# Replanning the TensorE work beside a 511-step scan: context work inside bursts of exps, groups of two, batches in turn

## The chip, the cores and the metric

The kernel runs on the 8 cores of one Trainium2 chip. Two cores share one of the four batches; each computes the outputs of 256 of its 512 tokens (every other token), and there is no communication between cores. Both cores of a pair run the scan over all 512 tokens. The metric is device time in microseconds (us) of the slowest core, median of several runs.

## The reference

Four layers follow each other on x (4 batches x 512 tokens x 128 features), with a context of 154 rows:

```
L0: x += mha(ln(x), ln(ctx))             8 heads of 16
    U = (ln(x) @ W_in.T + b_in) @ Bmat    64 wide
    for t in 0..511:  s = silu(s @ A.T) + U[t];  states[t] = s
    x += states @ Cmat;  x += mean(ctxb) @ W_prog.T + b_prog
L1: x = ln(mha(x, ctx) + x)               16 heads of 8
L2: x += causal self attention (16 heads of 8); x += cross attention to ctx; x += gelu mlp
L3: x += causal attention of ln(x) to ln(ctx), 16 heads of 64
```

The recurrence of L0 is the one part that can't be tiled: step t needs the state of step t-1.

## The kernel before

Tokens are worked in four blocks ("batches" in the program: `b` = 0 to 3) of 128. `make_plan()` writes out one list of steps, and each engine walks through that list and issues its own part of each. The list has three parts: an opening (L0's attention of block 0, projections), the scan, and a tail (L1 of block 3, L2, L3) of nearly 150 us.

**A scan step.** A scan step (`scan`, t = 1 to 511) is one fp32 matmul of 65x1 into `SCAN`, then ScalarE's Silu of the 64 values into `states_and_inputs` (L1248), then the next matmul. Between, TensorE runs filler ("warm") matmuls with zero weights, 512 and 128 columns wide. All the attention work of L0 (blocks 1 to 3), L1 (blocks 0 to 2), L2's self attention (`L2S`) and cross attention (`L2X`) of the first own tile is threaded between scan steps, one item a step. A step with such an item on TensorE has one filler of 256 columns in place of the 512 and 128 (`WARM_LESS`). TensorE works in order, so an item that waits holds back the next scan matmul.

**The items of an attention batch**, in their order:
- `max`: scores for the row maxima, one bank at a time (`max_bank()`; bank 0 alone during the scan). VectorE reduces the bank. `negate` cuts the maxima into three bf16 parts, and `negmaxT` turns them to rows with matmuls of 6 (or 3) output columns, four after each other on the same PSUM rows (L1009), into bank G1; VectorE copies them into the queries (L1412).
- a **burst**: all score units of a batch in one scan step, with ScalarE's Exp on them. Silu and Exp live in different tables, so a burst loads a table at each end. A burst opens with four fillers of 512 columns and has one filler between two scores (`warm_between`).
- `attend` (L1067): probabilities times values, in two kinds. `left` is one 128x128 matmul. `full` is four heads, each an fp32 matmul with 16 (L0: 32) output columns, head j on PSUM rows 32j to 32j+31.
- `weigh`, `attendedT`, `back`: transposition, division, transposition, output projection.

**The order** is set by two lists of items, `main` (chunk after chunk of 128 tokens) and `aside_work` (the context work of L1, L2X and L3; later L2's first tile), with `None` for a pause. Each scan step takes one item from one of the two. A chunk is ready only when the scan has passed its block. `slow_maxima` adds pauses. `JOIN` merges a burst of each list into one.

**The context work** (`context_work`) is key and value projections of the context: `keys(L1)`, `values(L1)`, `keys(L2X)`, `values(L2X)` at steps 2 to 20, then `keys3` (eight fp32 matmuls of 160 columns for L3's keys, each copied by two instructions of VectorE, L1288) from step 130, four steps apart, and `values3` (fp32 of 512 columns twice, 4x256 once) at steps 226, 230 and 234. `keys3`, `negmaxT`, `attendedT` and the projections `project` share the one bank G1; `values`, `weigh`, `back`, `turn` share G0. A write to a bank waits for the copy of the write before it.

**Other engines.** VectorE cuts projected queries and keys into three bf16 parts (`split3`, L1278 to L1282 and L1276), SP stores these to DRAM and loads them back stacked. GpSimd fills constant tiles at the start (L798, L801) and computes the power for layer norms (L847).

The steps at which items stand, t, are those of the plan; in the trace step t begins with the t-th `states_and_inputs<-bank` of ScalarE.

## Time and profile before

| | |
|---|---|
| runs | 520.58, 521.78, 523.38 us; median 521.78 |
| profiled execution: span of the slowest core (core 0) | 519.7 us (its own time is not given apart; the median of the runs lies 2.1 us above this span) |
| spans of the cores | 511.1 to 519.7 us |
| PE / PEld / DVE / ACT / POOL busy | 88% / 49% / 38% / 31% / 5% |
| scan on core 0 | first Silu at 45.8 us, last at 369.95 us |
| granted TensorE clock, mean | 0.97 to 0.98 |

PE's busy share holds the fillers, so it says little about a bound. The rows to read are ScalarE's: each `L1248` row is one scan step, and the idle time in brackets behind it is 0.37 us when nothing held the step up. A longer one is a step that something on TensorE delayed.

### The profile page before, as it was taken

What the parts mean: (1) busy time and instruction counts of PE and PEld (TensorE: products, weight loads), DVE (VectorE), ACT (ScalarE), POOL (GpSimd) and SP (SyncE); (2) the same over time, 40 slices, a digit from 0 to 9 for tenths busy, and PEclk for the clock granted to TensorE, in tenths of its full rate; (3) what the DMA queues carried; (4) which work ended last, traced back from release to release, by engine and by line L of the source; (5) the groups of instructions that cost most, each with busy time, mean ns of one, the idle gap of its engine ahead of it and who ended that gap; (6) DMA issues with size and microseconds to landing.
All of it is one profiled execution on the core that took longest, in us unless ns stands there. A gap on an engine that the chain in (4) does not pass through costs nothing.

```text
span 519.7 us, 9547 instructions; the slowest of 8 cores (511.1 to 519.7 us)
## 1 busy us (share of the span) xinstructions
PE 456.9 (88%) x3765; PEld 256.3 (49%) x3765; DVE 196.3 (38%) x575; ACT 158.9 (31%) x631; POOL 28.2 (5%) x60
## 2 busy tenths in 40 slices
PE   1386799999999999999999999999878878689987
PEld 0143455554545544445545454465445534348776
DVE  2546544022441521241523054403454772532522
ACT  1012123622235322335223623462250024026020
POOL 2108100000000000000000000000000000000000
PEclk9998799999999999999999999999996998989999
DMA  4393410000100020100010020000100100000000
GB/s 111 94 258 120 120 22 0 1 3 1 32 1 1 16 61 1 33 1 1 21 41 1 2 47 16 1 2 1 32 0 2 30 1 1 1 2 1 0 7 6
DMA packets 24388, 14.23 MB, mean 27 GB/s; under 512 B 20786, under 2 KB 23346, under 8 KB 24082
## 3 DMA queue, kind: packets, MB, share of 16 engines
q1 hardware_dynamic: 24056, 12.89, 9.5%
q10 hardware_dynamic: 288, 0.73, 0.5%
q8 instruction: 31, 0.51, 0.4%
q14 instruction: 13, 0.11, 0.1%
HBM read 10.19 MB, written 3.42 MB: 26 GB/s over the span
## 4 chain that ended last, share of the span: by engine, by line
PE 75%; DVE 12%; ACT 5%; issue 4%; DMA 3%; POOL 1%; SPq 0%; DVEq 0%; ACTq 0%; POOLq 0%
PE bank L863 73%; DVE negmax L1457 2%; DMA residual<-in_x 2%; ACT probs L1227 1%; ACT L1248 1%; DVE parts L1276 1%; ACT L1227 1%; PE bank L1098 1%; POOL rstd L847 1%; DMA parts_dram<-parts 1%; PE bank L895 1%; DMA L_queries<-parts_dram 1%; DVE parts L1278 1%; ACT probs_left L1227 1%; DVE projected L1279 1%
## 5 line engine op out<-in xcount | busy, mean ns | idle before, releaser
L863 PE MATMUL bank<-warm_columns,warm_weights 128*128 128x512 bf16 (+2 forms) x997 | 246.5, 313 | 5.4 <-ACT probs L1227 3.2
L863 PEld LDWEIGHTS bank<-states_and_inputs,params 128*65 128x65 f32 x1022 | 101.7, 137 | 125.4 <-ACT states_and_inputs L1248 115.4
L1248 ACT ACTIVATE states_and_inputs<-bank 64x1 f32<-64x1 f32 x511 | 83.9, 164 | 207.6 <-PE bank L863 207.5
L863 PE MATMUL bank<-states_and_inputs,params 128*65 128x1 f32 x1022 | 140.4, 206 | 1.1 <-ACT states_and_inputs L1248 0.9
L863 PEld LDWEIGHTS bank<-warm_columns,warm_weights 128*128 128x128 bf16 x997 | 90.2, 114 | 16.4 <-issue 7.9
L1457 DVE TENSOR_REDUCE negmax<-bank 128x2 f32<-128x320 f32 (+4 forms) x100 | 53.5, 548 | 58.5 <-PE bank L863 58.3
L1227 ACT ACTIVATE probs<-bank 128x512 f32<-128x512 f32 x64 | 37.1, 596 | 27.8 <-PE bank L863 27.3
L847 POOL TENSOR_TENSOR rstd<-rstd 128x1 f32<-128x1 f32 (+2 forms) x19 | 11.3, 592 | 439.3 <-DVE rstd L1321 439.3
L1473 DVE COPY attended<-bank 128x512 f32<-128x512 f32 (+1 forms) x10 | 5.8, 585 | 61.9 <-PE bank L863 61.9
L863 PE MATMUL bank<-L_queries,L_keys 102*128 102x128 bf16 (+4 forms) x224 | 24.2, 253 | 2.9 <-DVE L_queries L1412 1.9
L863 PE MATMUL bank<-L_keys,L_queries 96*128 96x160 bf16 (+2 forms) x96 | 24.9, 333 | 2.1 <-DVE negmax L1457 1.0
L863 PEld LDWEIGHTS bank<-L_queries,L_keys 102*128 102x128 bf16 (+4 forms) x224 | 17.9, 128 | 11.4 <-issue 3.2
L863 PE MATMUL bank<-consts 128*128 128x512 bf16 (+3 forms) x56 | 18.5, 330 | 0.0
L1412 DVE CAST L_queries<-bank 3x512 bf16<-3x512 f32 (+1 forms) x14 | 9.8, 697 | 15.3 <-PE bank L863 15.2
L863 PEld LDWEIGHTS bank<-L_keys,L_queries 96*128 96x128 bf16 (+1 forms) x96 | 11.2, 134 | 8.2 <-DVE negmax L1457 4.9
L1490 DVE RECIPROCAL reciprocals<-bank 128x16 f32<-128x16 f32 (+2 forms) x20 | 4.4, 218 | 26.7 <-PE bank L863 15.1
L1523 DVE TENSOR_TENSOR residual<-bank,residual 128x128 f32<-128x128 f32 (+1 forms) x10 | 3.2, 318 | 27.6 <-PE bank L863 27.6
L863 PE MATMUL bank<-L2S_queries,L2S_keys 102*128 102x128 bf16 x96 | 9.8, 230 | 2.2 <-DVE L2S_queries L1412 1.6
L1473 DVE COPY L_attended<-bank 128x512 f32<-128x512 f32 x2 | 1.4, 692 | 27.1 <-PE bank L863 27.1
L863 PE MATMUL bank<-normedT_own,params 128*128 128x128 f32 x56 | 9.9, 323 | 1.3 <-DVE L_queries L1385 0.7
L863 PE MATMUL bank<-consts,negmax_parts 128*6 128x128 bf16 (+2 forms) x98 | 10.0, 233 | 0.7 <-issue 0.4
L863 PE MATMUL bank<-probs,L_values 128*16 128x128 f32 (+1 forms) x192 | 10.6, 312 | 0.0
(170 smaller groups left out, 421.1 us busy)
## 6 DMA issues: line engine op xcount, KB each, us to landing
params<-in_params SPq DMA_DIRECT2D x1, 2125.0 KB, 16.7
parts_dram<-parts SPq DMA_DIRECT2D x10, 192.0 KB, 2.2
params<-in_params SPq DMA_DIRECT2D x1, 1670.0 KB, 11.1
L2S_keys<-parts_dram SPq DMA_DIRECT2D x8, 96.0 KB
parts_dram<-parts SPq DMA_DIRECT2D x3, 240.0 KB, 3.9
consts<-in_consts SPq DMA_DIRECT2D x1, 672.0 KB, 17.6
parts_dram<-parts SPq DMA_DIRECT2D x1, 576.0 KB, 3.1
L_queries<-parts_dram SPq DMA_DIRECT2D x1, 576.0 KB
```

The lines of the kernel that those rows point to most:

```text
L847: nc.gpsimd.tensor_tensor(RS[0:p, 1, at:at + n], RS[0:p, 0, at:at + n], RS[0:p, 2, at:at + n], ALU.pow).then_inc(rstd_ready, 1)
L863: return nc.tensor.matmul(out, lhsT, rhs, start=start, stop=stop, skip_group_check=True)
L895: ins = nc.tensor.transpose(G0[:, b * C:(b + 1) * C], rows, ident())
L1098: ins = nc.tensor.transpose(G0[:, p * 128:(p + 1) * 128], OS[side][:, p * C:(p + 1) * C], ident())
L1227: nc.scalar.activation(out, SBK[st.u % 2][:, 0:w], ACT.Exp).then_inc(p_ready, 1)
L1248: nc.scalar.activation(ZU[0:S, t:t + 1], SCAN[0:S, t:t + 1], ACT.Silu).then_inc(silu_ready, 1)
L1276: return nc.vector.tensor_copy(again[i], src)
L1278: link(nc.vector.tensor_copy(parts[0], x))
L1279: link(nc.vector.tensor_tensor(rest, x, parts[0], ALU.subtract))
L1412: nc.vector.tensor_copy(*negmax_rows(st)).then_inc(g0_free if st.args[-1] else g1_free, 1)
L1457: nc.vector.tensor_reduce(NMX[:, slot, h0:h0 + n_h], MB[i][:, 0:n_h * n].rearrange("p (h n) -> p h n", h=n_h), AXX, ALU.max, negate=True). ...
L1473: nc.vector.tensor_copy(OS[side][:, 0:n], OB[i][:, 0:n]).then_inc(o_free, 1)
```

## The change

All edits are in the plan, with small parts in the engines' code to carry them out:
- `keys` and `values` of L1 and L2X leave steps 2 to 20 and go into the burst of L0, in place of fillers; the first L0 maximum comes at step 23 and not at 25. `values3` goes into the bursts of L1, blocks 0 and 1. `keys3` starts at step 198, five steps apart or as soon as a step is free.
- A `full` attend of the scan is cut into two items of two heads (`pairs`). A `negmaxT` is cut into two items of two matmuls. The mask matmul of an L2S maximum becomes an item of its own (`mask_max`).
- Each of the L0 blocks 1, 2, 3 goes through products, `back`, layer norm, `u1`, `u2` alone and in turn, where before the products of all three were followed by one `back`, `u1` and `u2` of three blocks.
- The maxima of L1 block 1 and of L2X alternate between two banks, with no pauses.
- A pause is added ahead of `back`. Items that hold nothing for TensorE (`quiet`) can go beside a TensorE item in one scan step.
- What is left of the lists after step 511 (one item, `own_values` of block 2) goes into the tail.

```diff
+    def quiet(item):
+        no_pe.add(item)
+        return item
 ...
-    def max_bank():
-        i = mx_bank[0] = 0 if scanning[0] else 1 - mx_bank[0]
+    def max_bank(both=False):
+        i = mx_bank[0] = 0 if scanning[0] and not both else 1 - mx_bank[0]
 ...
+        if slow:
+            pause = [] if both_banks else [None]
+            return [x for m in range(n) for x in [lambda m=m: one(m)] + ([lambda m=m: mask(m), None] if layer.own_keys else pause)] + \
+                [quiet(lambda: negate(layer, b)), None, None, None, lambda: turned(0, (0, 1)), lambda: turned(0, (2, 3)), None,
+                 lambda: turned(1, (0, 1)), lambda: turned(1, (2, 3)), None, None]
 ...
-        n_parts = layer.packs if kind == "left" else 1
+        n_parts = layer.packs if kind == "left" else 1 + pairs
 ...
+            heads = (0, 1, 2, 3) if not pairs else (0, 1) if part == 0 else (2, 3)
 ...
-    context_work = key_prep(L1, "dve") + value_prep(L1) + [later("operand", L3)] + key_prep(L2X, "dve") + \
-        value_prep(L2X) + [lambda t=t: keys3(t) for t in range(E3 // 128)] + [later("left3")] + \
-        [lambda part=part: values3(part) for part in range(3)]
+    context_work = [lambda t=t: keys3(t) for t in range(E3 // 128)] + [later("left3")]
 ...
-        return [x for unit in layer.units(b) for x in attend(layer, b, unit)] + [None] + attended(layer, b) + \
-            [back(layer, b, 1), None]
+        return [x for unit in layer.units(b) for x in attend(layer, b, unit, True)] + [None] + attended(layer, b) + \
+            [None, back(layer, b, 1), None]
 ...
-    first = PAUSE + [None] * 8 + [x for b in range(1, NB) for x in slow_maxima(L0, b)] + \
-        [burst(*[(L0, b) for b in range(1, NB)])] + \
-        [x for b in range(1, NB) for x in products(L0, b)[:-2]] + [back(L0, 1, rest), None] + state_input(1, rest)
+    first = PAUSE + [None] * 6 + [x for b in range(1, NB) for x in slow_maxima(L0, b)] + \
+        [burst(*[(L0, b) for b in range(1, NB)], before=[values_1],
+               between=[warm_between, values_1_left, warm_between, keys_1, warm_between, values_2x, keys_2x],
+               after=[values_2x_left, operand_3])] + \
+        [x for b in range(1, NB) for x in products(L0, b) + state_input(b, 1)]
+    wide_values = [dict(before=[lambda: values3(0)], after=[lambda: values3(1)]), dict(before=[lambda: values3(2)])]
 ...
-    aside_work = [(2 + 3 * i if i < 7 else 130 + 4 * (i - 7) + (60 if i > 10 else 0), item)
-                  for i, item in enumerate(context_work)]
+    aside_work = [(198 + 5 * i, item) for i, item in enumerate(context_work)]
 ...
-    beside, now = [item for item in mlp(0) + wide(0) if item], 22
+    beside, now = remaining + [item for item in mlp(0) + wide(0) if item], 22 + len(remaining)
```

**TensorE, products of L1 block 0** (`bank4` holds the weighted values, `bank5` the scan, `bank2` the fillers). Before, a full unit of four heads a step:

```order
L863 MATMUL bank5<-states_and_inputs,params_1 65x1
L863 MATMUL bank2<-warm_columns,warm_weights 128x256
L863 MATMUL bank4<-probs,L1_values 16x128 x4
L863 MATMUL bank5<-states_and_inputs,params_1 65x1
L863 MATMUL bank2<-warm_columns,warm_weights 128x256
L863 MATMUL bank4<-probs,L1_values 16x128 x4
```

Now the same place has two heads a step:

```order
L885 MATMUL bank5<-states_and_inputs,params_1 65x1
L885 MATMUL bank2<-warm_columns,warm_weights 128x256
L885 MATMUL bank4<-probs,L1_values 16x128 x2
L885 MATMUL bank5<-states_and_inputs,params_1 65x1
L885 MATMUL bank2<-warm_columns,warm_weights 128x256
L885 MATMUL bank4<-probs,L1_values 16x128 x2
```

Four of these steps become eight for each L1 block.

**TensorE, right behind those products, now** (steps 212 to 218; `bank7` is G1, `bank6` is G0). Before, this place had no `ctx_operand_3` row, and the `attended` row stood behind two pauses:

```order
L885 MATMUL bank4<-probs,L1_values 16x128 x2
L885 MATMUL bank5<-states_and_inputs,params_1 65x1
L885 MATMUL bank2<-warm_columns,warm_weights 128x256
L885 MATMUL bank7<-ctx_operand_3,params_3 128x160
L885 MATMUL bank5<-states_and_inputs,params_1 65x1
L885 MATMUL bank2<-warm_columns,warm_weights 128x256
L885 MATMUL bank7<-ctx_operand_3,params_3 128x160
L885 MATMUL bank5<-states_and_inputs,params_1 65x1
L885 MATMUL bank2<-warm_columns,warm_weights 128x256
L1128 MATMUL bank6<-params_0,attended 128x128 x4
```

Two `keys3` (`ctx_operand_3`) have moved in ahead of `weigh` (`params_0,attended`), in neighbouring steps; a third stands between `weigh` and `attendedT`, a fourth behind `attendedT`.

**TensorE, the end of the scan.** Before:

```order
L863 MATMUL bank<-states_and_inputs,params 65x1
L863 MATMUL bank<-warm_columns,warm_weights 128x512
L863 MATMUL bank<-warm_columns,warm_weights 128x128
L863 MATMUL bank<-params,states_and_inputs 128x128
L863 MATMUL bank<-params,probs_mean 128x128
```

Now:

```order
L885 MATMUL bank<-normedT,params 128x128
L885 MATMUL bank<-states_and_inputs,params 65x1
L885 MATMUL bank<-warm_columns,warm_weights 128x256
L885 MATMUL bank<-params,normedT 128x128
L885 MATMUL bank<-params,states_and_inputs 128x128
L885 MATMUL bank<-params,probs_mean 128x128
```

The key projection of L2S block 2 (`normedT,params`) and its `own_values` (`params,normedT`) stand directly ahead of `state_out` of block 3 (`params,states_and_inputs`); before they stood nine steps earlier.

## Rows read from the trace of the kernel before

**Rows 1.** The cores' view: span and mean granted clock.
```profile
core 5: 516.3 us, clock 0.970
```

**Rows 2.** Core 0: stretch, its us, ScalarE busy us (Silus), granted clock, DMA.
```profile
196.17:206.79 10.62, 3.28 (x20) 1.00 0.00 0
164.84:167.56 2.72, 0.66 (x4) 1.00 0.03 6
45.76:64.26 18.50, 3.62 (x22) 0.81 0.39 104
112.40:124.62 12.22, 3.29 (x20) 1.00 0.01 3
188.90:196.17 7.27, 1.81 (x11) 1.00 0.01 2
266.45:278.93 12.48, 3.62 (x22) 1.00 0.01 1
```

**Rows 3.** Timeline of core 0, start of the scan (start us, us; idle before).
```profile
51.19 3.18 DVE L1276 COPY parts<-parts 128x320 bf16<-128x320 bf16 x1
...
53.16 0.64 SPq L761 DMA_DIRECT2D L_queries<-parts_dram  x1
...
55.24 0.34 PE L863 MATMUL bank<-params,context 128*32 128x32 f32 x8 [5.43 <-DVE L_values L1433]
```

**Rows 4.** Core 5, the same columns, two stretches.
```profile
44.77:58.02 13.25, 3.62 (x22) 0.84 0.39 109
...
297.90:301.20 3.30, 0.82 (x5) 0.54 0.24 54
```

**Rows 5.** Timeline of core 0, opening of the burst of L1 block 0.
```profile
157.98 0.41 PE L863 MATMUL bank<-L_queries,L_keys 102*64 102x128 bf16 x8
...
158.68 0.60 ACT L1227 ACTIVATE probs_left<-bank 128x512 f32<-128x512 f32 x1
```

**Rows 6.** Timeline of core 0, the two negmaxT of L1 block 0.
```profile
154.25 0.39 PE L863 MATMUL bank<-consts,negmax_parts 128*6 128x128 bf16 x4
...
154.88 0.17 ACT L1248 ACTIVATE states_and_inputs<-bank 64x1 f32<-64x1 f32 x1 [0.49 <-PE bank L863]
...
155.93 0.70 DVE L1412 CAST L_queries<-bank 6x512 bf16<-6x512 f32 x1 [0.57 <-PE bank L863]
156.14 0.16 ACT L1248 ACTIVATE states_and_inputs<-bank 64x1 f32<-64x1 f32 x1 [0.57 <-PE bank L863]
```

**Rows 7.** Timeline of core 0, a full unit of four heads of L1.
```profile
164.91 0.41 PE L863 MATMUL bank<-probs,L_values 128*16 128x128 f32 x8
165.25 0.19 PEld L863 LDWEIGHTS bank<-states_and_inputs,params 128*65 128x65 f32 x2 [0.21 <-ACT states_and_inputs L1248]
```

**Rows 8.** TensorE's groups by form (busy us, mean ns of one).
```profile
L863 PE MATMUL bank<-probs,L_values 128*16 128x128 f32 x128 | 7.0, 309 | 0.0
```

**Rows 9.** Timeline of core 0, a left unit: one head pack.
```profile
163.22 0.38 PE L863 MATMUL bank<-probs_left,L_values_left 128*128 128x128 f32 x2
```

**Rows 10.** Timeline of core 0, a keys3 that waits for G1.
```profile
135.70 0.77 DVE L1288 TENSOR_SCALAR L_keys<-bank,params 64x160 f32<-64x160 f32 x2
...
136.62 0.51 PE L863 MATMUL bank<-ctx_operand,params 128*128 128x160 f32 x2 [0.53 <-DVE L_keys L1288]
...
137.23 0.16 ACT L1248 ACTIVATE states_and_inputs<-bank 64x1 f32<-64x1 f32 x1 [1.06 <-PE bank L863]
```

**Rows 11.** Timeline of core 0, the copy ahead of weigh; the step behind back of L2S.
```profile
167.43 0.69 DVE L1473 COPY attended<-bank 128x512 f32<-128x512 f32 x1 [10.80 <-PE bank L863]
...
303.30 0.16 ACT L1248 ACTIVATE states_and_inputs<-bank 64x1 f32<-64x1 f32 x1 [1.01 <-PE bank L863]
```

**Rows 12.** Timeline of core 0, key projection of L2S block 1 and its own_values.
```profile
253.10 0.16 ACT L1248 ACTIVATE states_and_inputs<-bank 64x1 f32<-64x1 f32 x1 [0.37 <-PE bank L863]
...
255.08 0.28 DVE L1426 COPY L2S_values<-bank 128x128 f32<-128x128 f32 x1
...
255.47 0.52 PEld L863 LDWEIGHTS bank<-selection,normed 128*128 128x128 f32 x4 [0.35 <-issue]
```

More of the change, by code:

```diff
@@ L129 @@
 EARLY = 3
-PE_KINDS = set("turn project keys own_turn own_rows own_values keys3 values values3 state_out max negmaxT score attend "
+PE_KINDS = set("turn project keys own_turn own_rows own_values keys3 values values3 state_out max mask_max negmaxT score attend "
                "attendedT weigh back u1 u2".split())
@@ L304, in one @@
                 stacked = (loaded, first, 0) if m == 0 else ([], 0, second if m == len(layer.max_banks(b)) // 2 else 0)
[L305 to L310 removed]
+            masks, pairs = slow and layer.own_keys, slow and both_banks
+            add("max", layer, b, m, stacked, *max_bank(pairs), o_last[2],
+                needs["batch", layer.name, b] % SLOTS, not masks, mx=int(not masks), ba=int(m == 0))
@@ L311, in turned, with mask @@
+            if masks:
+                needs["masked", b, m] = plan[-1].args[4]
+        def mask(m):
+            add("mask_max", layer, b, m, needs["masked", b, m], needs["batch", layer.name, b] % SLOTS, mx=1)
+        def turned(half, groups):
+            g0, last = int(half and not scanning[0]), int(groups[-1] == 3)
             add("negmaxT", layer, b, half, needs["batch", layer.name, b] % SLOTS, needs["nm", layer.name, b],
-                "dve" if g0 else by, g0, g0=g0, g1=1 - g0)
+                "dve" if g0 else by, g0, groups, g0=g0 * last, g1=(1 - g0) * last)
@@ L318, in slow_maxima @@
+        return [lambda m=m: one(m) for m in range(n)] + [lambda: negate(layer, b), None, None] + \
+            [lambda half=half: turned(half, (0, 1, 2, 3)) for half in range(1 if layer.wide else 2)]
     def slow_maxima(layer, b):
-        n, items = len(layer.max_banks(b)), maxima(layer, b)
-        pause = [None] * 2 if layer.own_keys else [nothing] if (layer, b) in ((L1, NB - 2), (L2X, 0)) else [None]
-        return [x for item in items[:n] for x in [item] + pause] + items[n:n + 1] + [None] + items[n + 1:-1] + [None] + \
-            items[-1:] + [None, None]
+        both = layer is L2X or layer is L1 and b == 1
@@ L348, in step @@
             last = part == n_parts - 1 and (kind == "full" or unit == units[-1])
-            opens = part == 0 and (kind == "full" if layer.wide else unit == units[0])
+            opens = (part == 0 or kind == "full") and (kind == "full" if layer.wide else unit == units[0])
+            heads = (0, 1, 2, 3) if not pairs else (0, 1) if part == 0 else (2, 3)
             closes = last and (layer.wide or unit == units[-1])
@@ L352, in step @@
             i = o_bank(layer, b, p)
-            add("attend", layer, b, unit, part, at, left, opens, i, o_last[i], values, last, a=int(last))
+            add("attend", layer, b, unit, part, at, left, opens, i, o_last[i], values, last,
+                heads, a=int(last))
             if last and kind == "full":
@@ L516, in make_plan @@
     scanning[0] = False
-    assert not any(main) and not any(item for _, item in aside_work)
+    remaining = [item for item in main if item]
+    assert not any(item for _, item in aside_work)
     def mlp(i):
@@ L985, in _ @@
                 elif k == "max":
-                    layer, b, m, (loads, g0, g1), i, free, attended, _ = st.args
+                    layer, b, m, (loads, g0, g1), i, free, attended, _, whole = st.args
                     h0, n_h = layer.max_banks(b)[m]
@@ L1003, in _ @@
                                  all_keys(layer, h0 + h, together, n))
-                    if layer.masked(b):
+                    if layer.masked(b) and whole:
                         w = min(n, SPAN)
@@ L1022, in _ @@
                         n = 3 * layer.per_tile
-                        for j in range(4):
+                        for j in groups:
                             g = 4 * half + j
                             ins = mm(bank[STACK:STACK + n, j * C:(j + 1) * C], NM3[:, slot, n * g:n * (g + 1)], K("identb"))
-                    ins.then_inc(full, 1)
+                    if groups[-1] == 3:
+                        ins.then_inc(full, 1)
                 elif k == "score":
@@ L1067, in _ @@
                 elif k == "attend":
-                    layer, b, (kind, p, kb), part, at, left, opens, i, free, values, last = st.args
+                    layer, b, (kind, p, kb), part, at, left, opens, i, free, values, last, heads = st.args
                     if part == 0:
@@ L1082, in _ @@
                             mm(OB[i][:, 0:4 * w], PL[:, left.args[-1], p * C:(p + 1) * C], VL[layer][:, p, :])
-                        for j in range(4):
+                        for j in heads:
                             probs = PR[:, at.args[-1], j * C:(j + 1) * C]
```

99 lines of the change are left out of this document (54 added, 45 removed).

## The prediction

> **What bounds the kernel now.** I read the cores' view first, then ScalarE's rows of the scan. All eight cores run the same program, and the time is that of the slowest: core 0 in this execution, 519.7 us, while core 5 needed 516.3 [rows 1]. The scan fills 45.8 to 369.95 us. Twenty plain steps take 10.62 us, so the floor is 0.531 us a step [rows 2] (first row). The 511 steps would take 271 us at that floor and take 324; most of the rest is in five bursts of exps, which keep their scores and their table loads, and some 19 us, the terms below, in steps that an item on TensorE held up. The change works on those 19 us. An item is free if the next scan matmul can still start on time; the test for each item is when TensorE is done with it, seen from the Silu of its step.
>
> No item is free by being small. What counts is where it stands in TensorE's order, and which copy it waits for. There are always 511 steps, so work that is spread over more of them costs nothing by that alone.
>
> **The start (a).** At steps 2 to 20 of core 0, 22 steps take 18.50 us [rows 2] (third row), 6.8 over 22 x 0.531. A copy of VectorE took 3.18 us in the key split there, and `values(L1)` waited 5.43 us behind it [rows 3]; the clock was then granted at half for some steps (mean 0.81). The change takes all of this out of the place. What must still arrive is the load of the L0 queries, which the first maximum at step 23 needs; it was issued at 53.16 us [rows 3], and the step begins at 45.8 + 22 x 0.531 = 57.5, 4.3 us later: I take 0 (bounds 0 and 1). But the metric is a maximum. On core 5 the same 22 steps took 13.25 us [rows 4] (first row), 1.6 over the floor, of which I leave 1.0 for the clock: a mean of 0.84 is half clock for a third of the stretch, it was low before the scan began, and that stays. Core 0 gains 6.8 and would end at 512.9 by this term; core 5 gains 0.6 and ends at 515.7. So the slowest core gains 519.7 - 515.7 = **4.0** (bounds 0.6, if core 5 is the slowest of every execution, and 6.8, if core 0 is).
>
> **L0 in turn (b).** The 20 steps around `back`, `u1` and `u2` of three blocks take 12.22 us, 1.6 over the floor [rows 2] (fourth row). For one block each is a 128-column fp32 matmul, as in steps at the floor. **Gain 1.6.**
>
> **`values3` (c).** Its three steps cost 7.27 - 11 x 0.531 = 1.4 [rows 2] (fifth row). In a burst the one after the scores is covered by the last exps and the table load. Those ahead of the scores replace a filler: 512 columns of fp32 take some 0.64 us longer than one, and the scores were done at 158.39 where the exp began at 158.68 [rows 5], 0.29 of cover: 0.35 shown, and about 0.1 for the 4x256. **Gain 0.9.** The context work in the burst of L0 is as long as the fillers but for two places of 0.1: **loss 0.2** (bounds 0 and 1, if a score waits there for VectorE's key split).
>
> **Masks (d).** 22 steps with eight masked maxima take 12.48, 0.8 over [rows 2] (sixth row). A 512-column matmul alone fits. **Gain 0.8.**
>
> **`negmaxT` (e).** Here four matmuls run after each other: 0.39 us in all [rows 6]. The two steps of a batch wait 0.49 and 0.57 instead of 0.37, 0.32 a batch, 2.6 for eight. With two matmuls a step the group ends 0.11 earlier, and nearly all of that goes: I leave 0.02 a step and 0.03 for the copy of 0.70 us that the second half waits for, 0.9. In one place, step 456, L1's first half stands directly behind L2X's second, whose copy it needs: 0.5. **Gain 1.2.**
>
> **The products (f).** This is the term on which the forecast turns. A full unit of four heads makes a step of 2.72 / 4 = 0.68 us [rows 2] (second row), 0.15 over the floor; 29 such steps cost 4.4. Does half the heads take half the time? The eight matmuls (each fp32 matmul is two) take 0.41 us together [rows 7] and 0.309 each [rows 8]: all 128 of this form are 39 us of durations in 7.0 us of busy time. A left unit, which has two in place of eight, takes 0.38 [rows 9]. So four heads run beside each other on their four column groups, and the next scan load starts 0.34 after the group began whether it has four or two. Two heads leave it at about 0.33. The change then pays 0.14 in 59 steps, 8.2, where it paid 4.4. **Loss 3.8** (bounds: loss 4.5, if a half costs what a whole does; gain 4.4, if a half fits under the floor as `negmaxT` does).
>
> The Trainium skill has a rule that speaks against this part. TensorEngine Tiling (Array Packing), section Key Properties, says that different tiles can run their loads and matmuls in parallel and that a change of tiling mode drains TensorE. By it a half has the same streaming time and pays the drain once more; this sum goes by the rows and comes out the same way.
>
> **`keys3` (g).** Before, the eight cost 0.7 (one waited: 1.06 in place of 0.37 [rows 10]) and a projection behind the first 0.1. All G1 items wait for the copy of the one before, and two copies of keys take 0.77; an item that starts s after the Silu of its step lets the next Silu come s + 0.61 later (136.62 to 137.23 [rows 10]). Now `keys3(0)` at step 198 stands directly behind a `negmaxT` whose copy takes 0.70 [rows 6]: the copy ends 1.03 after that Silu, the step starts at 0.55, so 0.59 of wait and 0.67 of loss. Steps 213 to 220 hold `keys3`, `keys3`, `weigh`, `keys3`, `attendedT`, `keys3`, `back`. VectorE first copies the products (0.69 [rows 11]). Following each copy in turn: the second `keys3` loses 1.0, the third 0.3, `attendedT` 0.7, the fourth `keys3` 0.5 and `back` 0.2. In sum 3.4 against 0.8. **Loss 2.5** (bounds 1 and 4).
>
> **The pause ahead of `back` (h).** L2S's `back` waited 1.01 [rows 11], 0.64 over, for VectorE behind a split. It now comes a step later; 0.1 is left. **Gain 0.5.**
>
> **The end (i).** `own_values` is now behind step 511 and ahead of `state_out` of block 3, and the split of L2S's keys is one step before it. The same pair at 253.10 had its copy from 255.08 to 255.36, and TensorE went on at 255.47 [rows 12]: 2.37 after the Silu of the projection. `state_out` would have come 0.75 after it. It opens the tail, so nothing covers it: **loss 1.6** (bounds 1 and 2.4).
>
> **The clock (k).** On core 5 five steps took 3.30 us, 0.13 each over the floor, at a mean granted clock of 0.54 of full, half being 1.2 GHz [rows 4] (second row); this was behind the products of L2S and two long waits. The waits of (g) are of that kind. I take one such stretch more on the slowest core: **loss 0.7** (bounds 0 and 7, below).
>
> **Sum.** Gains 4.0 + 1.6 + 0.9 + 0.8 + 1.2 + 0.5 = 9.0. Losses 0.2 + 3.8 + 2.5 + 1.6 + 0.7 = 8.8. The profiled span of 519.7 goes to 519.5. The median of the runs is 2.1 over that span, and what lies around it doesn't change: **521.5 us**. Runs of this kernel spread by 0.3% about their median, and about 0.5% (2.6 us) is what a measurement can tell from no change.
>
> **The rivals.**
> - *Halves fit under the floor.* If the time of a group goes by its count of instructions, (f) is a gain of 4.4 and not a loss of 3.8: 521.5 - 8.2 = 513.3. The last bank's `negmaxT` behaves so. Against it: 39 us of durations in 7.0 us busy. The Trainium skill's page TensorE: Matmul & The Clock Gate, section "Wait — 56ns, not 53.3ns?", has about 62 ns of sequencer time for each matmul when hardware decode is off; eight would then be 0.50 us of issue, and four 0.25, which would be this rival. The trace's 0.34 from group to next load for eight doesn't fit that. Chance 0.14.
> - *Core 0 is always the slowest*, as its copy at the start meets GpSimd's fills longest. Then (a) counts 6.7: 518.8 us. For it: the long stall and the longest span are on one core. Against: on core 5 the same steps lost 1.6 and on core 0 6.8 in one execution, so the stall hangs on how that copy meets GpSimd's fills, and may fall on any core. Chance 0.16.
> - *The clock falls in the long runs of halves.* TensorE then streams at 1.2 GHz, a plain step costs 0.13 more and a half, whose two passes take twice as long, up to 0.4. L2S has 16 halves in a row, L2X and L1 block 2 have 16, L1's blocks 0 and 1 8 each, L0 three times 4. If half of the 60 are hit, 30 steps x 0.23 = 7: 528.5 us, slower than before. It decides from about 12 steps on. For it: the stretch on core 5. Against: eight whole units in a row kept the full clock on core 0, and halves have no less streaming in a microsecond. Chance 0.10.
>
> **How the numbers follow.** The forecast has 0.60. Its own range is 519.0 to 524.5. To leave out no more than 2 in 10, the range goes down to the first rival and up to a mild case of the third: 513.0 to 526.0. Faster than 519.2: 0.14 of the first rival, 0.11 of the second, 0.06 of the forecast: 0.31. Slower than 524.4: 0.09 of the third and 0.04 of the forecast: 0.13. The rest, 0.56, lies within 0.5%.
>
> **What would show it.** In the new profile: 22 plain steps at 0.531 at the start of every core; steps with two heads at 0.66 to 0.67, not 0.53; `keys3` at steps 198 and 214 with ScalarE idle by 1.0 to 1.4; `negmaxT` steps near 0.55; `own_values` copied 2 us after the last projection, and `state_out` behind it. I am wrong in the main if half a unit takes a step of 0.53, or if the clock is at half through the products.

## The result

The change makes the kernel slower: 530.67 us median (530.53 to 533.94, 4 runs) against 521.47 us (520.58 to 523.38, 4 runs), a ratio of 1.0176 (95% interval 1.0134 to 1.0219). The forecast was 521.5 us with a range of 513.0 to 526.0, most of the chance on no difference.

The cores' view of the changed kernel (span, mean granted clock), which answers to [rows 1]:

```profile
core 0: 525.8 us, clock 0.955
core 1: 526.6 us, clock 0.951
core 2: 524.2 us, clock 0.964
core 3: 526.2 us, clock 0.955
core 4: 523.2 us, clock 0.958
core 5: 528.5 us, clock 0.948
core 6: 527.8 us, clock 0.951
core 7: 528.5 us, clock 0.952
```

Every core is longer, and every clock is lower than the 0.97 to 0.98 of before. So the loss isn't one core's accident. The stretches view of core 0 (start:end us, its length, busy us of the engines; behind POOL the granted clock, the DMA share and GB/s), steps 1 to 22, 205 to 212, 213 to 220, 221 to 228:

```profile
44.37:56.91 12.54, 12.54 (x90) 6.21 (x89) 2.91 (x7) 3.61 (x22) 7.82 (x15) 0.83 0.31 94
169.76:175.10 5.34, 5.34 (x58) 2.73 (x58) 0.20 (x1) 1.32 (x9) 0.00 (x0) 1.00 0.00 0
175.10:182.89 7.79, 5.34 (x41) 4.02 (x41) 4.47 (x13) 1.31 (x9) 0.00 (x0) 0.92 0.01 2
182.89:188.69 5.80, 5.80 (x35) 4.02 (x34) 3.58 (x13) 1.31 (x9) 1.10 (x2) 0.52 0.00 0
```

Four things are to be seen. The start takes 12.54 us where it took 18.50 ([rows 2], third row). Eight steps of two heads take 5.34, so 0.667 each. The eight steps with the crowded `keys3` take 7.79 where the floor is 4.25, and PE is busy for 5.34 of them. And the eight steps behind them have nothing heavy in them, yet take 5.80 in place of 4.25: the clock is at half (0.52).

The same kind of row for core 5, the longest, steps 447 to 462, ahead of the joined burst: before first, then now.

```profile
321.17:330.31 9.14, 9.12 (x77) 4.62 (x76) 4.72 (x11) 2.63 (x16) 0.00 (x0) 1.00 0.01 2
```

```profile
326.33:338.30 11.97, 11.23 (x73) 5.91 (x73) 5.35 (x15) 2.63 (x17) 0.00 (x0) 0.63 0.00 0
```

Here 2.8 us are lost; before, the clock was full (1.00) in this place.

**Where 11.0 us went.** The slowest core hides what happens, as it is another one each time (of 60 further runs of the kernel before, core 0 is the slowest in 8, every other core in 5 to 9), so I add up the profiled execution over the cores. Their mean span goes from 515.4 to 526.4. That is more than in the mean of all runs, where it goes from some 516.5 to 524.3: the profiled execution of the changed kernel has the lowest mean clock of its four (0.954; the others 0.956 to 0.964), so the share of the clock in the table is larger than in a usual run. To part waits from the clock I take for each step the shortest of its eight times (one on each core): that is the step without bad luck. What a core has over it is the clock, and chance. A step that is slow at the lower clock on all eight cores stays in the shortest time; 460 to 463 are such steps.

| part of the span (us) | before | now | |
|---|---|---|---|
| up to the first Silu, mean of the cores | 44.3 | 44.7 | +0.4 |
| steps 1 to 22, mean | 15.0 | 11.9 | -3.1 |
| steps 23 to 510, sum of the shortest | 305.1 | 310.2 | +5.1 |
| the same steps, what the mean has over it | 1.1 | 6.5 | +5.4 |
| the tail, mean | 149.9 | 153.0 | +3.1 |

The fourth row goes with the clock, which is granted at half or in full: the scan ran at half clock (behind step 22) for 0.9 us in the mean of the cores before, and for 21.3 us now (16.6 in a second profiled execution, e5). These stretches lie at the same places on most cores: steps 198 to 200 on four, 219 to 228 on five, 354 to 362 on seven, and from 445, 450 or 459 to 463 on all eight.

The term-by-term account of the third row stands further down; first the experiments, as they say what causes what.

### The profile page after: what moved, and what is told of

Read it like the earlier page. It is cut to its first block, busy times and chain, and to the rows that moved or that the text cites. A ratio compares the mean times of both kernels' runs of the same rounds, so it can differ in the third digit from the quotient of the medians.

```text
span 528.5 us, 9490 instructions; the slowest of 8 cores (523.2 to 528.5 us)
## 1 busy us (share of the span) xinstructions
PE 467.8 (89%) x3713; PEld 263.9 (50%) x3713; DVE 194.9 (37%) x587; ACT 159.0 (30%) x631; POOL 28.9 (5%) x62
## 4 chain that ended last, share of the span: by engine, by line
PE 80%; DVE 10%; issue 3%; ACT 3%; DMA 2%; POOL 1%; DVEq 0%; SPq 0%; ACTq 0%; POOLq 0%
PE bank L885 77%; DVE negmax L1488 2%; DMA residual<-in_x 2%; ACT L1278 1%; ACT probs L1257 1%; PE bank L1128 1%; POOL rstd L869 1%; PE bank L917 1%; PE bank L1143 1%; DVE attended L1504 1%; DVE stats L1346 1%; DVE normed L1360 1%; DVE L_keys L1318 0%; DVE L_queries L1442 0%; DVE L_attendedT L1572 0%
## 5 line engine op out<-in xcount | busy, mean ns | idle before, releaser
L885 PE MATMUL bank<-warm_columns,warm_weights 128*128 128x512 bf16 (+2 forms) x937 | 241.0, 318 | 5.2 <-issue 2.7
L885 PEld LDWEIGHTS bank<-states_and_inputs,params 128*65 128x65 f32 x1022 | 105.6, 141 | 119.4 <-ACT states_and_inputs L1278 108.6
L885 PE MATMUL bank<-states_and_inputs,params 128*65 128x1 f32 x1022 | 142.6, 209 | 1.0 <-ACT states_and_inputs L1278 0.6
L885 PEld LDWEIGHTS bank<-warm_columns,warm_weights 128*128 128x128 bf16 x937 | 89.9, 117 | 17.5 <-issue 10.6
L885 PE MATMUL bank<-probs,L_values 128*16 128x128 f32 (+1 forms) x192 | 17.3, 297 | 0.1
L885 PE MATMUL bank<-consts,negmax_parts 128*6 128x128 bf16 (+2 forms) x98 | 13.4, 244 | 0.6 <-DVE L2X_queries L1442 0.3
L885 PE MATMUL bank<-probs,L2S_values 128*16 128x128 f32 x192 | 13.2, 293 | 0.3
L885 PE MATMUL bank<-L2S_keys,L2S_queries 96*128 96x512 bf16 x24 | 10.2, 430 | 3.0 <-issue 1.7
L1554 DVE TENSOR_TENSOR residual<-bank,residual 128x128 f32<-128x128 f32 x12 | 3.5, 292 | 23.2 <-PE bank L885 23.2
```

Of the source, the lines that this page charges most:

```text
L885: return nc.tensor.matmul(out, lhsT, rhs, start=start, stop=stop, skip_group_check=True)
```

## The experiments

Beside the median and the ratio to the kernel before I give the mean of all cores' spans over all runs, which scatters less than that of the slowest: 516.4 to 516.8 for the kernel before, 524.3 for the changed one.

**e1: full units whole, in the same steps.**

```diff
+    def whole_then_idle(items):
+        return [x for item in items for x in [item, lambda: None]]
...
-        return [x for unit in layer.units(b) for x in attend(layer, b, unit, True)] + [None] + attended(layer, b) + \
+        return [x for unit in layer.units(b) for x in (whole_then_idle(attend(layer, b, unit)) if unit[0] == "full" else attend(layer, b, unit))] + [None] + attended(layer, b) + \
```

> The changed kernel with its full units whole again: four heads in the step where the first half stood, and nothing but the fillers in the step of the second half, so that every other item keeps its step. Theory A (a half costs what a whole does, 0.14 us over the floor; the clock falls behind waits, not because of the halves): the 58 steps of halves cost 8.1 us over the floor now; 30 of them go back to 0.53, so the scan is 3.8 to 4.1 us shorter on every core, the low stretches of the clock at steps 199, 220, 354 and 449 stay, and the time goes from 530.7 to about 526.7. Theory B (the clock falls because of the halves): the low stretches go too and the time is 522 or less. Theory C (time goes by the count of instructions): no change.

527.38 us, ratio 1.0125 (1.0094 to 1.0155); mean of all cores 519.6. Steps 205 to 212 on core 2, in the stretches view:

```profile
169.95:174.80 4.85, 4.85 (x62) 2.42 (x62) 0.69 (x1) 1.32 (x8) 0.00 (x0) 1.00 0.01 3
```

Four steps of 0.68 and four of 0.53 take 4.85; eight of halves took 5.34. The shortest times of all product steps sum to 4.4 us over the floor in place of 8.1: 3.7 back. This is as theory A has it, and theory C (count of instructions) is out. Two of the places with a low clock stayed: somewhere in 198 to 230 on six cores, and from 447 to 459 on to 463 on seven. So the halves aren't what lowers the clock there, and theory B is out, too. One thing went that the edit doesn't touch: the step of the first L2S maximum took 0.71 us in the mean of the cores in place of 2.16. With it went the low clock at 354, on all eight cores, which theory A had as staying.

**e2: `keys3` apart.**

```diff
-    aside_work = [(198 + 5 * i, item) for i, item in enumerate(context_work)]
+    aside_work = list(zip((160, 164, 168, 236, 240, 244, 248, 252, 254), context_work))
```

> The changed kernel with the eight keys3 at steps 160, 164, 168, 236, 240, 244, 248, 252, where no other item stands near; all else in its step. Theory A: the waits at steps 198 and 213 to 220 go (3.0 to 3.5 us over the floor at full clock), and with them the low clock at steps 198 to 200 and 219 to 228 (1.5 to 2.8 and 1.7 to 1.9 us on the cores that had it): about 525.5 us. Theory B (the clock falls because of the halves): only the waits go, and steps 220 to 228 stay at 0.67: about 527.5 us.

523.20 us, ratio 1.0036 (1.0006 to 1.0066); mean of all cores 518.2. More than expected: with this one line the time is 7.5 us shorter (6.1 in the mean of the cores). A part of that, 0.9 in the mean, is a wait that the line doesn't touch, see below. Steps 213 to 228 on core 5:

```profile
174.68:183.28 8.60, 8.60 (x69) 4.52 (x68) 3.96 (x15) 2.63 (x17) 1.10 (x2) 1.00 0.00 0
```

They took 13.6 on core 0 of the changed kernel (7.79 + 5.80, above). The clock is full; no core has a low stretch between 198 and 228. In the shortest times 3.8 us of waits went (`keys3` 2.6, `attendedT` 0.8, `back` 0.4). The step of the first L2S maximum fell to 1.29, again without being touched, and the low clock at 357 to 362 is left on three cores.

**e3: the maxima of L2S eight steps later, on two banks.**

```diff
-            return [x for m in range(n) for x in [lambda m=m: one(m)] + ([lambda m=m: mask(m), None] if layer.own_keys else pause)] + \
+            return [x for m in range(n) for x in [lambda m=m: one(m)] + ([lambda m=m: mask(m)] if layer.own_keys else []) + pause] + \
...
-        both = layer is L2X or layer is L1 and b == 1
+        both = layer is not L0 and not (layer is L1 and b in (0, 2))
...
-    tile = PAUSE + slow_maxima(L2S, 0) + [burst((L2S, 0))] + products(L2S, 0) + front(L2X, 0, 1, "dve") + \
+    tile = PAUSE + [None] * 8 + slow_maxima(L2S, 0) + [burst((L2S, 0))] + products(L2S, 0) + front(L2X, 0, 1, "dve") + \
```

> The changed kernel with the maxima of L2S at steps 362 to 377 on two banks, in place of 354 to 376 on one: the first comes 8 steps (4.2 us) later, what follows keeps its step. Theory A: the first maximum waits for the load of the queries (1.25 us at least, 1.95 on core 5), and the clock falls behind that wait. Both go: 1.3 to 1.9 of wait and 0.6 to 0.8 of clock, 2.0 to 2.9 us in all, about 528.2 us; masked maxima on two banks cost nothing new. Theory B (the clock falls at this point for another reason, such as the mask matmuls): steps 362 to 370 are at 0.67 to 0.78 and only 1.3 to 1.9 is gained: 529 us.

529.23 us, ratio 1.0146 (1.0115 to 1.0177); mean of all cores 523.5, 0.8 less. In the time that is less than expected, and inside the interval of no change. In the trace the wait is gone, no core has the clock low between 354 and 377, and the profiled mean is 1.8 us shorter; but core 0 then fell at 431, and lost 4.2 us up to 459. The trace shows the mechanism. The time shows no gain, and that the next drop of the clock took it back is argued from core 0 alone.

**e4: the kernel before, with the context work in the burst of L0 alone.**

```diff
+        [burst(*[(L0, b) for b in range(1, NB)], before=[values_1],
+               between=[warm_between, values_1_left, warm_between, keys_1, warm_between, values_2x, keys_2x],
+               after=[values_2x_left, operand_3])] + \
```

> The kernel before, with one part of the change alone: the key and value projections of L1 and L2X go from steps 2 to 20 into the burst of L0. Theory A: the first 22 steps take 11.7 to 12.5 us on every core (18.5 on core 0 and 13.1 on the best before); the burst grows by 0.2. Core 0 gains 6, core 5 about 0.6; the slowest core is then one at 515 to 516 where it was 519.7: 518 us, 3.5 less than before. Rival (core 0 is the slowest in every execution): 515.5. Rival (the load of the L0 queries or a score in the burst waits): no gain, 521.

516.69 us, ratio 0.9910 (0.9886 to 0.9934); mean of all cores 512.4. The best part of the change is worth 4.3 us alone, as forecast for (a). The slowest core's row has come down from 519.7 to

```profile
core 7: 514.6 us, clock 0.973
```

and the spans lie within 3.4 us of each other (511.2 to 514.6) where they had 8.6.

**e5: meant to put `own_values` behind `state_out`.** The edit takes what is left of the list after the scan and puts it behind `state_out`. But `own_values` is the item of step 511 itself, and nothing is left over: the program was the changed kernel once more.

> The changed kernel with own_values of block 2 behind the two state_out of block 3, where it stood ahead of them; the scan is untouched. Theory A: the wait of 1.63 us that opens the tail goes, and the clock, which is low from about 3 to 11 us behind the last Silu on every core of the changed kernel, stays high there: the tail goes from 153 us to about 150.5, and the time from 530.7 to 528.5. Rival (the copies of the split, which VectorE does first, hold the layer norm behind state_out just as long): the tail stays over 152.5 us.

530.47 us, ratio 1.0151 (1.0101 to 1.0201); mean of all cores 524.7. It says nothing of the end, only that the changed kernel repeats. **e9** leaves step 511 free, so that the item is left over:

```diff
-            if not item or item[0] == JOIN or busy and item[0] and item[0] not in no_pe:
+            if not item or t == T - 1 or item[0] == JOIN or busy and item[0] and item[0] not in no_pe:
...
-    main = second(last, "stack") + PAUSE + run([(L1, last)]) + [back(L1, last, 1), None] + \
+    opening = second(last, "stack")
+    main = opening[:2] + remaining + opening[2:] + PAUSE + run([(L1, last)]) + [back(L1, last, 1), None] + \
...
```

> The changed kernel with step 511 left free, and own_values of block 2 behind the two state_out of block 3 (in e5 it stayed the item of step 511, so e5 was the changed kernel once more). Theory A: state_out no longer waits 1.56 us; VectorE still does the split of the keys first, so the sum onto the residual comes 0.5 us later than in the kernel before and not 1.6 or more. The tail's first 10 us lose 1.1, and with the wait the low clock at 3 to 11 us behind the last Silu goes or shortens: tail 151 us in the mean of the cores where it is 153.0, time 528.7. Rival (the low clock there comes from the scan's last steps): tail 152.

529.47 us, ratio 1.0137 (1.0100 to 1.0175); mean of all cores 522.4, 1.9 less. The time alone doesn't tell it from the changed kernel (their intervals overlap); the trace does. The end of the scan on core 4, timeline, of the changed kernel:

```profile
369.90 0.16 ACT L1278 ACTIVATE states_and_inputs<-bank 64x1 f32<-64x1 f32 x1 [0.37 <-PE bank L885]
...
371.35 0.28 DVE L1456 COPY L2S_values<-bank 128x128 f32<-128x128 f32 x1
371.78 0.46 PE L885 MATMUL bank<-params,states_and_inputs 128*128 128x128 f32 x2 [1.56 <-DVE L2S_values L1456]
372.60 0.29 DVE L1554 TENSOR_TENSOR residual<-bank,residual 128x128 f32<-128x128 f32 x1 [0.96 <-PE bank L885]
```

and of e9:

```profile
371.27 0.16 ACT L1279 ACTIVATE states_and_inputs<-bank 64x1 f32<-64x1 f32 x1 [0.37 <-PE bank L886]
371.49 0.49 PE L886 MATMUL bank<-params,states_and_inputs 128*128 128x128 f32 x2
...
372.71 0.28 DVE L1555 TENSOR_TENSOR residual<-bank,residual 128x128 f32<-128x128 f32 x1
```

`state_out` starts 0.22 behind the last Silu where it started 1.88 behind it, and the sum onto the residual comes at 1.44 and not 2.70. The tail is 150.4 us in the mean, 2.6 less: 1.3 by this. The rest goes with the clock, which is low for 15.4 us of the tail in place of 23.0.

**e6: the maxima of L2X with pauses** (and those of L2S without; the joined burst at 459, `own_values` at 507).

```diff
-            pause = [] if both_banks else [None]
+            pause = [] if both_banks and layer is not L2X else [None]
```

> The changed kernel with a pause behind each maximum of L2X and none behind those of L2S (two banks there, too); the joined burst comes at step 459 and own_values inside the scan. Theory A (the clock falls at steps 445 to 463 because TensorE waits behind VectorE at 447 and 449 and at 456): with the maxima of L2X two steps apart no step from 420 to 458 is over 0.65, the clock stays high there and the joined burst takes 8.3 us; own_values in the scan gives 1.6 and its clock back: 525 us or less. Theory B (it falls for the many steps with a filler of 256 columns in a row, which stay): low from 445 on again, and about 528 us.

525.25 us, ratio 1.0063 (1.0026 to 1.0100); mean of all cores 518.8. No core has a low clock between 412 and 459, the joined burst takes 8.32 on all of them, and the tail is back at 148.9. It doesn't part the waits from the fillers, as both became better. **e7** does:

```diff
-            scan.args = (t, () if after_burst else WARM_LESS, scan.args[2])
+            scan.args = (t, () if after_burst else (512,) if 439 <= t <= 460 else WARM_LESS, scan.args[2])
```

> The changed kernel with a filler of 512 columns in place of 256 in the steps 439 to 460 that have an item; all else in its step. Theory B (TensorE does too little in these steps): the clock stays high through steps 445 to 463, 2 to 3.5 us less on the cores that had it low, 528 us. Theory A (the waits at 447, 449 and 456): low as before, and the steps of negmaxT are 0.1 longer: 531 us.

525.99 us, ratio 1.0099 (1.0062 to 1.0136); mean of all cores 521.3. That is 2 us less than theory B had. Core 1, steps 439 to 446, 447 to 455 and 456 to 462, changed kernel:

```profile
320.50:324.84 4.34, 4.34 (x33) 1.99 (x31) 3.59 (x8) 1.31 (x8) 0.00 (x0) 0.91 0.02 4
324.84:331.91 7.07, 6.87 (x41) 3.73 (x40) 3.68 (x13) 1.48 (x10) 0.00 (x0) 0.50 0.00 0
331.91:337.74 5.83, 5.50 (x33) 2.88 (x33) 1.78 (x3) 1.15 (x7) 0.00 (x0) 0.50 0.00 0
```

and the last two of e7:

```profile
324.72:330.45 5.73, 5.42 (x41) 2.54 (x40) 3.58 (x13) 1.48 (x10) 0.00 (x0) 1.00 0.00 0
330.45:335.14 4.69, 4.26 (x33) 2.03 (x33) 1.88 (x3) 1.15 (x7) 0.00 (x0) 1.00 0.00 0
```

The same instructions (41 and 33 matmuls), each filler of 256 columns made one of 512, and 2.5 us less. The waits behind VectorE at 447, 449 and 456 stand as they stood (the first two 0.1 longer), but no core has the clock low there. So the waits alone, which my theory A had as the cause, don't lower it at this place. Nor are they needed: in the first row PE is busy throughout (4.34 of 4.34 us), its eight steps are at 0.53 but for the last, and the clock fell in step 445, ahead of the first wait, at 447. The steps are thin, and with a fuller TensorE they keep the clock. **e11** asks the same at 193 to 235 and 354 to 376:

> The changed kernel with fillers of 512 columns in place of 256 in the steps 193 to 235 and 354 to 376 that have an item other than products. The waits at 198, 214 to 220 and 354 stay as they are. Theory A (here, where e2 took the waits away and the low clock went with them, the waits pull the clock down): low at 198 to 200, 218 to 228 and 354 to 362 as in the changed kernel, 531 us. Theory B (the thin steps do, as at 445 to 463): high throughout, 2.5 us less on the slowest cores, 528 us.

529.94 us, ratio 1.0153 (1.0110 to 1.0196); mean of all cores 524.4. Its edit is that of e7 with `193 <= t <= 235 or 354 <= t <= 376`, products left out. In the trace theory B holds for the first place: no core is low between 198 and 228, though step 214 still takes 1.55 us. With e2 that makes two ways to keep the clock there, to take the waits away or to fill the steps, so at that place both have a part. At 354 it isn't shown: only two cores are low, for 4 steps, but the first maximum's step was 1.38 us in the mean here and not 2.16, and with a step of 1.29 (e2) or 1.30 (e9) only three cores and one were low with the narrow fillers, too. In the time nothing is gained, as theory A had it for another reason: the shortest times are 1.2 us longer (`negmaxT` steps 0.65 in place of 0.53 or 0.62, masked maxima up to 0.63), and the later drop, from 445 on, was there on all cores. Wide fillers keep the clock and cost steps.

**e8: what paid, together.** Whole units; `keys3` at 158, 162, 166 and 236 to 252; first L0 maximum at 25; the maxima of L2S on two banks from step 358, those of L2X as in e6; `own_values` at step 494.

> The parts of the change that paid, together: context work and values3 in the bursts, L0 in turn, masks and halves of negmaxT as items, a pause ahead of back; but whole units of four heads, keys3 at free steps, the first L0 maximum at step 25 again, the maxima of L2S 4 steps later on two banks, those of L2X with pauses, and own_values at step 494. Against the kernel before: start 3.5 to 4.3, values3 0.5, u1 and u2 1.1, masks 0.8, negmaxT 1.2, back 0.5, keys3 0.7, less 0 for the products: 8.5 to 9 us, 512.5 us. Theory B (the new run of items in a row costs the clock in any case): 516 or more, not better than the kernel before with the context work moved alone.

512.71 us, ratio 0.9835 (0.9782 to 0.9888); mean of all cores 508.1. As expected, but for two cores with the clock low at 432 to 454. **e10** (fillers of 384 there, `turn` of L1 six steps and L2X's maxima eight steps later):

> The kernel e8_mended, with fillers of 384 columns in place of 256 in the steps 417 to 461 that have an item, turn(L1) of block 2 six steps later (behind back of L2S, with 1.06 us lost in its step now), and the maxima of L2X 8 steps later so that VectorE has fewer of them in neighbouring steps. In e8 cores 1 and 4 had the clock low at steps 432 to 454, for 4.6 us, and were the slowest (512.7 and 515.5 us); the others end at 504.7 to 510.7. If the thin steps do it, that stretch stays high on all cores and all end below 511: 511 us. If it is chance by core: no difference to e8, 512.7.

514.25 us, ratio 0.9854 (0.9829 to 0.9880); mean of all cores 509.0. Missed by 3 us. The low stretch at 432 went, but the moved `turn` now stands four steps ahead of L2X's, whose step 407 takes 1.87 us on every core, and the clock falls behind that. **e12** has the fillers alone:

```diff
-            scan.args = (t, () if after_burst else WARM_LESS, scan.args[2])
+            scan.args = (t, () if after_burst else (384,) if 396 <= t <= 453 else WARM_LESS, scan.args[2])
```

> The kernel e8_mended with one edit: fillers of 384 columns in place of 256 in the steps 396 to 453 that have an item; turn(L1) and the maxima of L2X where e8 has them (in e10 turn(L2X) waited 1.3 us at step 407, 4 steps behind turn(L1), and the clock fell there). If thin steps set the clock, no core has it low at 432 to 454 or 401 to 406, and the slowest core is under 510.5: 511.3 us or a little less, 1.4 better than e8 in the median and closer together. If it doesn't depend on them: 512.7 with single cores at 513 to 515 in some runs.

512.21 us (511.94 to 512.62), ratio 0.9824 (0.9797 to 0.9852); mean of all cores 507.4. It beats both kernels: 9.3 us under the one before. The expected 1.4 us against e8 didn't come: it is 0.5, within what the runs scatter. Steps 427 to 453, core 4 of e8:

```profile
305.46:324.02 18.56, 18.56 (x117) 9.62 (x116) 9.60 (x23) 4.44 (x28) 0.00 (x0) 0.58 0.00 1
```

the last 25 steps ahead of its fall, 407 to 431, on the same core:

```profile
294.84:308.11 13.27, 13.27 (x103) 6.21 (x102) 6.86 (x19) 4.10 (x25) 0.00 (x0) 1.00 0.19 44
```

steps 427 to 453 on core 2 of e8, which kept the clock:

```profile
302.62:317.22 14.60, 14.58 (x117) 7.04 (x116) 9.54 (x23) 4.43 (x27) 0.00 (x0) 1.00 0.00 1
```

and on core 2 of e12:

```profile
304.44:319.36 14.92, 14.92 (x117) 7.04 (x116) 9.55 (x23) 4.43 (x28) 0.00 (x0) 1.00 0.00 1
```

The 25 steps ahead on core 4 take 0.531 each, at full clock: no wait stands near this fall either. Behind step 22 no core of e12 has a low clock in the scan. The half clock costs 4.0 us here (18.56 against 14.60), and the wider fillers cost 0.3 (14.92). As six of eight cores of e8 kept the clock here without them, one profiled execution can't show alone that the fillers did it. The spans of e12 lie within 4.0 us:

```profile
core 0: 505.9 us, clock 0.980
...
core 4: 509.9 us, clock 0.977
```

The five runs of e12 spread by 0.7 us, where the six of e8 did by 6.7.

## Why the prediction was wrong

It was wrong in its number and in its sign: no difference was the likeliest, and the kernel is 1.8% slower. It was 9.0 us short for the slowest core's span (519.5 forecast, 528.5 now). The rows here are the sum's terms, measured in the shortest times of each step (for (a), (i) and (k), in the means of the cores; the tail's +1.5 of (k) is what (i) leaves of its 3.1). New waits at 447 and 449 (+0.3) and a shorter burst of L2S (-0.2) stand in no row:

| step | forecast (us) | measured |
|---|---|---|
| (a) start | -4.0 on the slowest core | -3.1 in the mean; e4: -4.3 of the time |
| (b) L0 in turn | -1.6 | -1.1: three `u2` of 0.70 stay |
| (c) `values3`, context in the burst | -0.7 | -0.5: gain 1.4; bursts +0.23, +0.48, +0.20 |
| (d) masks | -0.8 | -0.8 |
| (e) `negmaxT` | -1.2 | -0.7 |
| (f) products in halves | +3.8 | +3.7; e1 undoes it |
| (g) `keys3` | +2.5 | +3.0 in the place itself |
| (h), (i) pause; end | -0.5, +1.6 | -0.5, +1.6 |
| not in it: wait of the first L2S maximum | 0 | +1.2 |
| (k) the clock | +0.7 | +5.4 in the scan, +1.5 in the tail; +0.7 more at 461 to 463, where it was low on all eight |

**The step that failed is (k), the clock.** The prediction took "one such stretch more on the slowest core: loss 0.7 (bounds 0 and 7)". It had the waits of (g) as the cause, but priced the waits and the fall of the clock as if they came once. The changed kernel has four such places, each of which hits four to eight cores, and 21.3 us of the scan in the mean run at half clock. In place of 0.7 us the clock took 5.4 in the scan, 0.7 at 461 to 463 and some 1.5 in the tail. Its third rival gave nearly the time (528.5) with a chance of 0.10, but by the wrong mechanism: it put the fall into the long runs of halves. These kept the full clock on every core (0.667 a step at 1.00), and with whole units in their place it still fell at the other places, for 13.7 us in the mean (e1).

What lowers it was read too narrowly. The rows of before showed a fall only behind long waits [rows 3, 4], so I looked for waits. But from 445 on the clock fell on core 1 with PE busy for 4.34 of 4.34 us and no long step ahead of it, and so it did at 432 on two cores of e8. What the place in the changed kernel has is an item in 18 of the 22 steps from 439 on, and each of these steps has a filler of 256 columns in place of 512 and 128. By the plan the change raised the number of such steps in the scan from 180 to 233, and the prediction named them only by what they cost at full clock, nothing. The sentence that e7 refutes is that "work that is spread over more of them costs nothing by that alone": each step with an item gives up 384 columns of filler. The waits aren't cleared by that. At 198 to 228 taking them away was enough (e2), at 354 the low clock came and went with the wait (e1, e3), and how the 5.4 us divide between waits and thin steps stays open.

The Trainium skill, TensorE: Matmul & The Clock Gate, section "A second HAM failure mode: psum-queue depth-cycling", tells of a kernel whose TensorE is idle for short times between groups of matmuls, often enough that its clock goes back and forth. The rows here aren't that picture. PE shows no idle time ahead of the fall on core 1, and e7 has the full clock (1.00) with 0.31 and 0.43 us of idle time in its two rows. What the two programs differ in is the width of the fillers, at the same 74 matmuls.

**The wait of the first L2S maximum was missed.** Its distance from the query projection is 18 steps, as before, so I gave it no cost. But its step took 2.16 us in the mean in place of 0.95. Core 2, timeline:

```profile
263.00 0.17 ACT L1278 ACTIVATE states_and_inputs<-bank 64x1 f32<-64x1 f32 x1 [0.37 <-PE bank L885]
264.36 0.10 PEld L885 LDWEIGHTS bank<-L2S_keys,L2S_queries 96*128 96x128 bf16 x1 [1.47 <-issue]
```

The view names no releaser for the 1.47 us. That the scores wait for the load of the queries is read from e3, where the same maximum stands 8 steps later and its step takes 0.53. SP issued it 6.5 to 7.4 us behind the projection's Silu on the eight cores, and 5.4 to 6.0 before, since the store ahead of it landed later; the store itself was issued at the same distance (2.2). Why it landed later isn't settled: e1, e2 and e9, which touch nothing near it, had 0.71, 1.29 and 1.30 in this step, the changed kernel once more (e5) 1.88. A DMA that is on time by a few tenths of a microsecond has no margin to be counted on.

**What was right.** (f): two heads leave TensorE when four do. On core 2 a half, and the next scan load:

```profile
171.72 0.40 PE L885 MATMUL bank<-probs,L_values 128*16 128x128 f32 x4
172.04 0.19 PEld L885 LDWEIGHTS bank<-states_and_inputs,params 128*65 128x65 f32 x2 [0.21 <-ACT states_and_inputs L1278]
```

Four matmuls in 0.40, eight in 0.41 [rows 7]; the next load 0.32 behind their start, and 0.34 behind that of eight. So the first rival, by which the time goes with the count, is out, and what the Trainium skill says of tiles side by side (TensorEngine Tiling (Array Packing), section Key Properties) agrees with the trace. (g): the chain of copies, followed, was right step by step, each within 0.2 us. Core 2, steps 213 to 217:

```profile
177.56 0.78 DVE L1318 TENSOR_SCALAR L_keys<-bank,params 64x160 f32<-64x160 f32 x2
...
178.48 0.51 PE L885 MATMUL bank<-ctx_operand,params 128*128 128x160 f32 x2 [0.83 <-DVE L_keys L1318]
...
179.09 0.17 ACT L1278 ACTIVATE states_and_inputs<-bank 64x1 f32<-64x1 f32 x1 [1.37 <-PE bank L885]
...
181.97 0.17 ACT L1278 ACTIVATE states_and_inputs<-bank 64x1 f32<-64x1 f32 x1 [1.17 <-PE bank L885]
```

The second `keys3` loses 1.0 (1.37 idle against 0.37), as forecast, and `attendedT` 0.8 against 0.7. (a) was right in kind and size, and its rival, that core 0 is always the slowest, is out by the runs (8 of 60). (e) missed 0.5 of its 1.2: the first half of a second group still waits for the copy (0.62 a step), step 456 lost 0.6 as forecast, and the half at step 460 ran at the lower clock on every core (0.83).

## What to carry to other kernels

- Sum what a change does to the engine whose clock follows its load, stretch by stretch: a filler that an item displaces is part of the item's price, and where the clock falls, the price is at least 0.13 us on every step behind it. In this kernel the low clock, by thin steps and waits together, was 5.4 us of the scan, of 11.0 by which the mean core's span grew in the profiled execution, with most of the steps looking free.
- Undo the parts of a mixed change one at a time. Here the part with the context work alone gave 4.3 us, undoing one line of `keys3` places gave 7.5 (some of it from a wait that the line doesn't touch), and the parts that paid, with the clock kept up, gave 9.3.
- When the metric is the slowest of eight cores, compare the shortest time of each step over the cores with the mean: the first shows what the program costs, the second what chance and the clock add.

## What the runs showed of the hardware that was not expected

- The clock can fall with TensorE busy throughout: on core 1 of the changed kernel after steps of 0.53 us with PE at 4.34 of 4.34 us, on core 4 of e8 after 25 such steps. Wider fillers with the same instructions kept it in e7 on all eight cores, where all eight had lost it. Fillers of 384 columns did in e12 through 27 steps where two of eight cores had fallen (18.56 against 14.92 us), which is less evidence; the runs also spread less (0.7 us against 6.7).
- The clock of the tail goes with what opens it: with `own_values` ahead of `state_out` it was at half for 23.0 us in the mean of the cores, behind it for 15.4. Over all programs, it was 19.6 to 25.2 in the seven that have it ahead, and 12.8 to 17.5 in the seven others.
- SP's store of the L2S queries, with the same neighbours and issued at the same distance, landed 1 us later in one program than in another, on all eight cores (4.3 to 5.2 us behind its issue against 3.3 to 3.9). What it depends on was not tried.
